# Transposing DMAs for the tiles of a second LayerNorm, in place of TensorE products and ScalarE copies

### What is the reference?

```python
def layernorm(x, eps=1e-5):                       # no scale, no shift
    m = mean(x, axis=-1); v = var(x, axis=-1)
    return (x - m) / sqrt(v + eps)

# x: (8, 2048, 1024) float32, 16 heads of 64
def attn(x):
    q, k, v = split(x @ w_qkv.T)                  # heads
    qp = exp(q @ rf.T / 8 - norm(q)); kp = exp(k @ rf.T / 8 - norm(k))
    kv = kp.T @ v                                 # per head, over all 2048 rows
    out = (qp @ kv) / (qp @ sum(kp) + 1e-6)
    return out @ w_out.T + b_out

def ffn(x):
    return relu(x @ W1 + b1) @ W2 + b2            # 1024 -> 4096 -> 1024

x = x + attn(layernorm(x))
x = x + ffn(layernorm(x))                         # the second LayerNorm
```

### Which lines change?

The second LayerNorm's tiles are no longer turned by TensorE and copied by ScalarE. SyncE issues one transposing DMA for each, from `ub` straight into its place in `uT`, as soon as the tile is normalized and the chunk's q products have read the old content. The normalization of a tile waits until the DMA of the tile two before it has landed, and the first FFN product of each half waits for that half's eight DMAs. The first LayerNorm is as it was.

```diff
@@ -121,7 +121,7 @@
             return PP[i // 2][:, (i % 2) * 512:(i % 2 + 1) * 512]
 
 
-        TBK = [2 + n % 2 for n in range(16)] + [0, 1, 6, 7] * 3 + [6, 7, 0, 1]
+        TBK = [2 + n % 2 for n in range(16)]
 
 
         m_x = [sem(f"x_in{g}") for g in range(NT)]
@@ -133,6 +133,8 @@
         m_wo = [sem(f"wo_in{i}") for i in range(2)]
         m_w1 = [sem(f"w1_in{i}") for i in range(8)]
         m_w2 = [sem(f"w2_in{i}") for i in range(8)]
+
+        m_tr = [sem(f"tr_in{g}") for g in range(NT)]
         m_out = sem("out_done")
 
         p_t, p_k, p_nk, p_v, p_p, p_kv, p_ks = [
@@ -178,6 +180,14 @@
                 xload(g)
             s.wait_ge(g_b1, 16)
             s.dma_start(out=bias[:], in_=b2_h).then_inc(m_b2, 16)
+            for g in range(NT):
+                c = g // 4
+
+                s.wait_ge(p_q, c * 8 + 8)
+                s.wait_ge(d_u, 16 + g + 1)
+                s.dma_start(out=uT[:, c * 4096:(c + 1) * 4096].rearrange("p (d t) -> p d t", d=8)
+                            [:, :, (g % 4) * 128:(g % 4 + 1) * 128], in_=ub[g % 2][:],
+                            transpose=True).then_inc(m_tr[g], 16)
             for n in range(15):
                 s.wait_ge(d_o, 48 + n + 1)
                 s.dma_start(out=out_h[n * 128:(n + 1) * 128, :], in_=xt(n)).then_inc(m_out, 16)
@@ -459,8 +469,6 @@
                             rb(0, 2 * (j - 4))
                             rb(0, 2 * (j - 4) + 1)
                     else:
-                        if j in (2, 3):
-                            tr(16 + 4 * (c - 2) + j)
                         if 3 <= j <= 6:
                             rb(c - 1, 2 * (j - 3))
                             rb(c - 1, 2 * (j - 3) + 1)
@@ -477,8 +485,6 @@
                         nqprod(c + 1)
                     if s4 == 1:
                         den(c + 1)
-                    if s4 >= 2:
-                        tr(16 + 4 * c + s4 - 2)
 
             def ffn1(gp, th, ic):
                 lo = 2 * (ic % 2)
@@ -486,7 +492,8 @@
                 if ic % 4 == 0:
                     t.wait_ge(m_w1[2 * gp + ic // 4], 16)
                     if gp == 0 and ic == 0:
-                        t.wait_ge(a_ut, 16 + 8 * (th + 1))
+                        for g in range(8 * th, 8 * th + 8):
+                            t.wait_ge(m_tr[g], 16)
                 w = W1s[gp % 2][ic // 4]
                 for dc in range(8):
                     for r in range(2):
@@ -542,17 +549,10 @@
                 if ic < 4:
                     rb(3, 2 * ic)
                     rb(3, 2 * ic + 1)
-                    if ic in (1, 2):
-                        tr(16 + 8 + 1 + ic)
                 else:
-                    if ic >= 6:
-                        tr(16 + 12 + ic - 6)
                     wo(12 + ic - 4, 4)
             for s8 in range(8):
                 ffn2(0, 0, s8)
-                if s8 == 1:
-                    tr(30)
-                    tr(31)
             for blk in range(1, 8):
                 for ic in range(8):
                     ffn1(blk // 2, blk % 2, ic)
@@ -568,7 +568,7 @@
                 s.activation(out=rstd[:, n:n + 1], in_=lnv[:, n:n + 1], func=AF.Exp, scale=-0.5).then_inc(a_rs, 1)
 
             def ut(n):
-                c, s4 = (n % 16) // 4, n % 4
+                c, s4 = n // 4, n % 4
                 s.wait_ge(p_t, n + 1)
                 s.copy(out=uT[:, c * 4096:(c + 1) * 4096].rearrange("p (d t) -> p d t", d=8)[:, :, s4 * 128:
                                                                                               (s4 + 1) * 128],
@@ -681,8 +681,6 @@
                         mcopy(5 + j)
                     if c == 1 and j == 1:
                         recip(0)
-                    if c >= 2 and j in (2, 3):
-                        ut(16 + 4 * (c - 2) + j)
                 if c < 2:
                     qexp(c, 7)
 
@@ -694,9 +692,7 @@
                 ln(n0)
                 ln(n0 + 1)
                 recip(c + 1)
-                ut(n0)
                 ln(n0 + 2)
-                ut(n0 + 1)
 
             def hidden(gp, th, ic):
                 blk = 2 * gp + th
@@ -732,22 +728,16 @@
             hidden(0, 0, 0)
             ln(27)
             hidden(0, 0, 1)
-            ut(26)
             hidden(0, 0, 2)
-            ut(27)
             hidden(0, 0, 3)
             hidden(0, 0, 4)
             ln(28)
             hidden(0, 0, 5)
             ln(29)
             hidden(0, 0, 6)
-            ut(28)
+            ln(30)
             hidden(0, 0, 7)
-            ut(29)
-            ln(30)
             ln(31)
-            ut(30)
-            ut(31)
             for blk in range(1, 8):
                 for ic in range(8):
                     hidden(blk // 2, blk % 2, ic)
@@ -769,7 +759,9 @@
 
             def norm(n):
                 v.wait_ge(a_rs, n + 1)
-                if n >= 2:
+                if n >= 18:
+                    v.wait_ge(m_tr[n - 18], 16)
+                elif n >= 2:
                     v.wait_ge(p_t, n - 1)
                 v.tensor_scalar(out=ub[n % 2][:], in0=xt(n % 16), scalar1=mv[:, 2 * n:2 * n + 1],
                                 scalar2=rstd[:, n:n + 1], op0=OP.subtract, op1=OP.mult).then_inc(d_u, 1)
```

### Where does the old version spend its time?

How to read it: one execution, slowest core, us unless ns; L and a number is a source line. 1 busy time by engine, 2 the same in 40 slices (tenths; PEclk the granted TensorE clock), 3 DMA queues, 4 the chain that set the end, 5 groups by cost and what they waited for, 6 DMA issues and landing times.

```text
span 800.1 us, 10583 instructions; the slowest of 8 cores (795.9 to 800.1 us)
## 1 busy us (share of the span) xinstructions
PE 750.5 (94%) x3984; PEld 348.7 (44%) x3984; DVE 268.7 (34%) x358; ACT 223.7 (28%) x342; POOL 94.9 (12%) x67
## 2 busy tenths in 40 slices
PE   2756999999999999999999999999999999999998
PEld 1322555455334343444444444444444444444443
DVE  4346573224348575624520310301302203103013
ACT  3232554345644443322113022021031130120210
POOL 4005940000003140400500000000000000000000
PEclk9978999999999999999999999999999999999999
DMA  8995000035400001500930550004150000003114
GB/s 171 206 202 191 1 2 28 1 47 98 70 1 1 2 0 20 88 1 1 150 61 1 106 105 0 1 1 79 38 95 1 1 1 0 1 8 151 52 53 158
DMA packets 9584, 43.82 MB, mean 55 GB/s; under 512 B 1584, under 2 KB 1584, under 8 KB 6720
## 3 DMA queue, kind: packets, MB, share of 16 engines
q0 software_dynamic: 4352, 25.30, 18.8%
q1 hardware_dynamic: 5184, 17.84, 6.3%
HBM read 60.05 MB, written 8.39 MB: 86 GB/s over the span
## 4 chain that ended last, share of the span: by engine, by line
PE 84%; DMA 7%; DVE 5%; issue 2%; ACT 1%; POOL 0%; DVEq 0%; SPq 0%; ACTq 0%; POOLq 0%
PE P L514 28%; PE P L494 27%; PE P L440 7%; PE P L307 7%; PE P L428 6%; DMA xr<-x 5%; PE P L281 3%; DMA wk_bf<-wk 2%; DVE ub L774 2%; PE T L266 1%; DVE bnst L765 1%; PE P L402 1%; PE P L379 1%; PE P L390 1%; PE P L321 1%
## 5 line engine op out<-in xcount | busy, mean ns | idle before, releaser
L925 DVE TENSOR_TENSOR xr<-xr,P 128x1024 f32<-128x1024 f32 x63 | 76.8, 1221 | 331.7 <-PE P L514 331.7
L494 PE MATMUL P<-uT,w_a 128*128 128x512 bf16 x512 | 112.3, 379 | 1.5 <-ACT uT L573 1.5
L494 PE MATMUL P<-uT,wo_bf 128*128 128x512 bf16 x512 | 111.2, 379 | 0.0
L707 ACT ACTIVATE h_odd<-P,b_sb 128x1024 bf16<-128x1024 f32 x32 | 35.6, 1113 | 180.8 <-PE P L494 180.8
L707 ACT ACTIVATE wq_bf<-P,b_sb 128x1024 bf16<-128x1024 f32 x32 | 35.6, 1112 | 159.4 <-PE P L494 159.4
L494 PEld LDWEIGHTS P<-uT,w_a 128*128 128x128 bf16 x512 | 49.7, 98 | 61.7 <-issue 2.5
L494 PEld LDWEIGHTS P<-uT,wo_bf 128*128 128x128 bf16 x512 | 50.0, 98 | 60.5
L281 PE MATMUL P<-uT,wk_bf 128*128 128x512 bf16 x256 | 64.2, 410 | 2.5 <-ACT uT L573 2.5
L440 PE MATMUL P<-uT,wq_bf 128*128 128x512 bf16 x256 | 60.3, 379 | 0.0
L266 PE MATMUL T<-ident_bf,ub 128*128 128x128 bf16 x256 | 22.6, 240 | 38.7 <-DVE ub L774 38.6
L514 PE MATMUL P<-w_a,wq_bf 128*128 128x512 bf16 x256 | 57.3, 386 | 0.6 <-DVE xr L925 0.6
(11 more groups left out here) (85 smaller groups left out, 604.0 us busy)
## 6 DMA issues: line engine op xcount, KB each, us to landing
xr<-x SPq DMA_DIRECT2D x16, 512.0 KB, 22.5
w_a<-w POOLq DMA_DIRECT2D x8, 1024.0 KB, 12.2
out<-xr SPq DMA_DIRECT2D x15, 512.0 KB, 2.6
wo_bf<-w POOLq DMA_DIRECT2D x4, 1024.0 KB, 12.9
w_c<-w POOLq DMA_DIRECT2D x4, 1024.0 KB, 15.5
wv_bf<-wv POOLq DMA_DIRECT2D x2, 1024.0 KB, 29.0
wq_bf<-wq POOLq DMA_DIRECT2D x2, 1024.0 KB, 43.5
wo_bf<-wo POOLq DMA_DIRECT2D x2, 1024.0 KB, 14.3
```

Source lines behind the costliest of these rows:

```text
L494: ins = t.matmul(bank(lo + r), w[:, (ic % 4) * 1024 + dc * 128:(ic % 4) * 1024 + (dc + 1) * 128], uT[:, ch * 4096 + dc * 512:ch * 4096 + ( ...
L707: s.activation(out=h[blk % 2][:, ic * 1024:(ic + 1) * 1024], in_=PP[ic % 2][:], func=AF.Relu, bias=b1s[:, i:i + 1]).then_inc(a_h, 1)
L925: v.tensor_add(xt(g), xt(g), PP[lo // 2][:]).then_inc(d_o, 1)
```

### How fast was the old version?

| | |
|---|---|
| time, median of 3 runs | 800.47 us (799.77 to 800.5) |
| the profiled execution: time / span | 801.7 / 800.1 us |
| span of the eight cores | 795.9 to 800.1 us |
| TensorE busy | 750.5 us (94%) |
| TensorE weight load busy | 348.7 us (44%) |
| VectorE busy | 268.7 us (34%) |
| ScalarE busy | 223.7 us (28%) |
| GpSimd busy | 94.9 us (12%) |
| chain that ended last | 84% TensorE, 7% DMA, 5% VectorE |
| products with the identity, both LayerNorms | 256, 22.6 us busy |

### What did the forecast say?

The prediction took TensorE as the limit where the change acts. Removed products and waits, 14 x 0.45 + 1.5 + 1.5 = 9.3 us, less about 1 us where DMAs meet weight loads, led to 792 us, range 788 to 812 us.

### What happened to the run time?

Run time stayed within half a per cent, up by 0.27%.

The changed kernel took 803.56 us (median of 10 runs, 801.02 to 825.24) beside 800.6 us for the kernel before in the same runs: a ratio of 1.0027, 95% interval 1.0015 to 1.004. It is slower by about a quarter of a per cent; the prediction had said faster. Runs in which one die ran at a lower clock as a whole are left out of the ratio.

A forecast was written before the change was run, and what follows sets the result against it.

The forecast's parts named there:

- what the transposes cost: TensorE, second LayerNorm's tiles: removing their products and the waits around them gains 14 x 0.45 + 1.5 + 1.5 = 9.3 us.
- two kinds of waits: TensorE: 1.5 us before the first FFN product (PSUM banks held by an uT copy), 1.5 us estimated for normalized tiles.
- the transfer by itself: SyncE's queue: a transposing DMA of 256 KB takes 3 to 6 us; up to 6.2 us each is hidden.
- a removed instruction shortens the time: TensorE, where the change acts: products follow almost without a gap, so each one removed saves time unless a wait replaces it.
- the last two tiles: Before the first FFN sum: counted as nothing, since TensorE waits there until 385.75 us for VectorE's normalizations.
- the price of the DMA beside weight loads: Where transposing DMAs meet weight loads: about 1 us lost.
- The rival named in the prediction: DMAs of 10 us: fourth normalization 7.6 us late, TensorE loses 18 us over three chunks, 809 us; slower by over 0.2%: 0.30.

### Why was the prediction wrong?

**The main cause.** The transposes filled time that TensorE would otherwise have waited. With them gone it reached the broadcasts of the normalizer earlier than VectorE had freed their two PSUM banks, waited 1.37 + 0.23 us in each of two chunks and up to 3.2 us in a third stretch (where late DMAs held VectorE as well), and behind such waits the granted clock fell to its lower level, at 1.6 or 3.3 us a time. The waits alone took back 4.5 of the 10.9 us that the stretch could have lost (135.6 us on a core without a fall, 131.1 us without the waits), and on the slowest core three falls took 8.2 us more. With four banks in place of two for these broadcasts, and nothing else changed, the kernel took 789.8 us, 1.0% under the kernel before, in place of 803.56 us, 0.27% over it; the stretch from the first to the last output projection was then 131.1 us on all eight cores, where the original has 141.9 us and the change 135.5 to 144.7 us.

**Right: what the transposes cost.** Fourteen tiles at 0.45 us and two kinds of waits made 9.3 us. With the waits for VectorE taken away the stretch that holds those fourteen tiles is 10.9 us shorter, and the time 9.9 us. The sum was somewhat small, in part because it took waits as the views list them: a listed wait of 0.64 us moves the next start by 0.80 us (core 0 of the kernel before, 363.61 us in place of 359.36 + 3.45).

**Right: the transfer by itself.** Taken at 3 to 6 us, it landed in 3.1 us in two of the stretches, and no normalization there waited for one.

**Wrong: that a removed instruction shortens the time, because TensorE is the limit.** The prediction said "unless a wait takes its place" and then looked for such a wait only at the last two tiles and behind the DMA. The margin stood in the trace of the original, core 6, VectorE's first two scalings, and TensorE's second and third pair of broadcasts:

```profile
262.45 1.28 DVE L853 TENSOR_TENSOR qp<-P,qp 128x512 bf16<-128x512 f32 x2
```

```profile
263.50 0.75 PE L402 MATMUL P<-rRb,expf_bf 16*128 16x512 bf16 x2
...
266.23 0.60 PE L402 MATMUL P<-rRb,expf_bf 16*128 16x512 bf16 x2
```

The first of the two scalings ends at about 262.45 + 0.64 = 263.09 us, 0.4 us ahead of the broadcast that needs its bank. Four tiles of a chunk are 4 x 0.45 = 1.8 us. The difference, 1.4 us, is about the wait that came (1.37 us). That it fits so well is in part luck: the sum leaves out three terms that nearly cancel. TensorE also lost a short wait for a tile ahead of it (0.35 us between the starts), a broadcast starts 0.2 us behind the end of the scaling that it needs, and that scaling itself came 0.5 us sooner than before (27.2 in place of 27.7 us behind the first output projection product). The view of waits lists nothing here, though the second broadcast of the pair was already held a little, by 0.15 us: its pair takes 0.75 us, the next one 0.60 us.

**Wrong: nothing was counted for the clock.** A core without a fall in that stretch (0, 2 and 5) was 6.3 us faster there than before; core 4 with three falls was 2.8 us slower. The time is that of the slowest of eight cores: in the profiled run four cores have two or three falls before 360 us, and the gain of the lucky ones (791.3 us) is not seen. In the other eight runs that the ratio rests on, which have no trace, the fastest core took 790.0 to 795.1 us and the slowest 799.5 us or more. The Trainium skill, "TensorE: Matmul & The Clock Gate", section "HAM oscillation — how this bites in real kernels", describes a kernel whose idle gaps let the clock fall again and again; the rows here agree in kind, though the gap behind which the clock fell here, 1.4 us, is shorter than that kernel's.

**Wrong in part: the price of the DMA beside weight loads.** It was put at about 1 us. In the third stretch, beside two weight loads, the longest transfer of each core took 6.7 to 10.8 us, so the normalization two tiles later was late by up to 2.75 us and the third wait grew from 0.27 us (as it is with the DMAs left out) to as much as 3.19 us, with a fall of the clock on five cores. With the DMAs left out, and the waits of the first two chunks as they were, the kernel took 796.42 us, so 4 to 6 us of the loss hang on the DMAs (4 by the ratios to the kernel before, 1.0027 and 0.9973, and 6 by the medians). With four banks the normalizations still waited up to 2.8 us for a DMA, and this reached TensorE on no core before the end of the stretch.

**Right, but not the whole: the last two tiles.** They were counted as no gain, since VectorE's normalizations stand before the first FFN sum. The two waits around them (1.17 and 0.63 us, with 1.33 us of products between) became one of 3.2 us, as core 6 of the kernel before and core 4 of the changed one show:

```profile
387.71 22.47 PE L514 MATMUL P<-w_a,wq_bf 128*128 128x512 bf16 x96 [0.63 <-DVE xr L925]
```

```profile
390.17 22.57 PE L521 MATMUL P<-w_a,wq_bf 128*128 128x512 bf16 x96 [3.18 <-DVE xr L917]
```

The part behind the last output projection took about 1.7 us more, because now the clock fell there on all eight cores, before on one.

**The rival named in the prediction** (DMAs of 10 us holding up VectorE in every chunk, 809 us) came true in one stretch only, and by less: a transfer of about 10 us made a normalization 2.75 us late, not 7.6 us (7.5 by its own rows, 246.4 + 2 x 10 - 258.89), because of a chunk's four transfers only one took that long (their median on that core was 4.7 us).

**What made VectorE late.** Its squares took 2.56 us in place of 0.40 us while GpSimd added the bias. With those additions held back they took 0.42 us, and both waits of the first two chunks and the last one were gone. The Trainium skill, "SBUF — State Buffer", section "SBUF: two separate sides", says that a VectorE operation with two SBUF inputs and a GpSimd operation take a shared pair of ports as an exclusive lock; the trace agrees, the long square being issued 0.1 us behind the start of an addition and ending 0.3 us behind its end. That kernel still took 798.7 us, since its late DMAs then cost up to 4.8 us and 4.2 us.

**Left open.** With products and DMAs both in place, and the products' time thus not gained, the kernel was 0.37% (3 us) slower than the original. In its profiled run a core loses up to 1.4 us up to the last output projection and 1.7 us by a fall of the clock behind it, on core 5 2.8 us in all; but that run was a short one (801.04 us), and what made single cores of others take up to 803.9 us was not seen. Nor do the runs show why, of cores with the same wait, only some fall.

### What carries over to other kernels?

Work taken off the busiest engine pays only as far as its partners are ahead of it: before counting it, measure the margin at each shared buffer behind the work (release time against time of need), and compare it with what is removed, 0.4 against 1.8 us here. If the margin is smaller, give the buffer more copies in the same change; two free PSUM banks made 803.56 us into 789.8 us. And with eight cores and a clock that drops behind short waits, count a wait at more than its length, and for the unluckiest core.

### What was not expected of the hardware?

- A wait of 1.4 us on TensorE, in a stretch where it is otherwise always busy, was followed by a fall of the granted clock on some cores and not on others with the same waits to 0.01 us: 4 of 8 in the first stretch, 1 of 8 in the second. In the first stretch the fall cost 3.3 us on core 4 and 1.6 us on the three others.
- A transposing DMA of 256 KB from SBUF to SBUF landed in 3.1 us alone, with 1.23 us of issue on SyncE, and in 18 to 26 us beside four weight loads. The Trainium skill, "Advanced Engine Details and Errata", section "X-Bar Transpose (TRN2)", says that transposing DMAs are as fast as regular ones; for a single transfer this did not hold: a plain store of 512 KB landed in 2.6 us, so the transposing one moves under half as much in the time, and the measurement decides.
